# Edge-stage loads issued by ScalarE, one group ahead, in place of SyncE

## What was changed

SyncE's `edge_loads` goes (it stands in the kernel before, above). The same loads are issued by ScalarE inside its step. `over_steps` gets an argument `ahead`, so that ScalarE's step s also sees group s+1. In step s ScalarE first copies the sums of group s-2, then issues the loads of group s+1 (q; in layer 1 also the two row loads and the three window loads, each with its base read into a register), in layer 0 the coefficients of group s, and then goes on with its former work. The loads of group 0 come before the first step. The waits for the stored tables move from SyncE to ScalarE.

```diff
         eng.wait_ge(sem, n)
 
 
-def over_steps(eng, k, body, lag, look):
+def over_steps(eng, k, body, lag, look, ahead=0):
 
 
     def step(i, r):
 
-        body([Group(i, r - d, k) if not isinstance(i, int) or 0 <= i * TWELVE + r - d < NG else None for d in range(lag + 1)])
+        body([Group(i, r - d, k) if not isinstance(i, int) or 0 <= i * TWELVE + r - d < NG else None
+              for d in range(-ahead, lag + 1)])
     for t in range(LOOP[0] * TWELVE):
         step(0, t)
     too_far = look(eng) if isinstance(k, int) else None
...
-            def edge_loads(n):
-                L = layers[n]
...
-                all_passes(sp, lambda k: over_steps(sp, k, lambda gs: loads(gs[0]), 0, look_beyond))
             for c in range(NCH):
                 store_h(0, c)
             sp.wait_ge(q_rows_set, 1)
             sp.dma_start(q_short.rearrange("(c p e) -> p c e", p=PS, e=P), q_rows.rearrange("p (c e) -> p c e", e=P))\
               .then_inc(q_stored, 16)
-            sp.wait_ge(q_stored, 16)
-            sp.wait_ge(span_set, 4)
-            edge_loads(0)
             for c in range(NCH):
                 store_h(1, c)
-            edge_loads(1)
+            for u in range(NU):
+                store_p(u)
             left = N - (P - 1) * M
             rows = out[0:(P - 1) * M, :].rearrange("(p m) f -> p m f", m=M)
@@ -827,6 +753,47 @@
                 cq = CQ[n]
                 no = OUT[n].stop - OUT[n].start
+                def load_coefs(g):
+                    wait(act, L.Z_set, g.order() * 2 - 4)
+                    act.nop().then_inc(L.load_go, 1)
+                    tiles = slice(FULL * J, T) if g.tail else bass.ds(g.s * J, J)
+                    act.dma_start(coef0[:, g.b, 0:g.nj, :], edge[:, tiles, :]).then_inc(L.coef_in[g.b], 16)
+                def load_q(g):
+                    wait(act, L.block_set, g.tiles_before(n, -1))
+                    act.nop().then_inc(L.load_go, 1)
+                    act.dma_start(q_b[:, g.b], q_short[bass.ds(g.s * NPM * P, NPM * P)].rearrange("(i e) -> i e", e=P)
+                                  .partition_broadcast(P)).then_inc(L.q_in[g.b], 16)
+                def load_rows(g):
+                    b, ne = g.b, g.nj * P
+                    edges = slice(FULL * GE, EPAD) if g.tail else bass.ds(g.s * GE, GE)
+                    wait(act, L.apart_set, (g.order() - 2) * NSUB)
+                    act.nop().then_inc(L.load_go, 1)
+                    act.dma_start(rows_b[0:NREL, b, 0:ne], typ_short[edges].partition_broadcast(NREL)).then_inc(L.rows_in[b], 16)
+                    act.dma_start(rows_b[NREL:P, b, 0:ne], dst_short[edges].partition_broadcast(WS)).then_inc(L.rows_in[b], 16)
+                def load_pwin(g):
+                    wait(act, L.ex_done, g.order() - 2)
+                    act.nop().then_inc(L.load_go, 1)
+                    for i in range(NSUB):
+                        base = act.value_load(sub_bases[0:1, bass.ds(g.s, 1), i], min_val=0, max_val=NPAD)
+                        act.dma_start(att_tab[NREL:P, g.b, i, :, 0:KA],
+                                      p_table[bass.ds(base, WS), :].rearrange("p (a k) -> p a k", k=KA)).then_inc(L.pwin_in[g.b], 16)
+                def next_loads(g):
+                    if not g.tail:
+                        load_q(g)
+                    if n == 1:
+                        load_rows(g)
+                        load_pwin(g)
                 def attention(g):
                     act.wait_ge(L.score_set, g.order())
                     act.activation(score_r[:, 0:g.nj], score[:, 0:g.nj], ACT.Relu).then_inc(L.score_r_set, 1)
@@ -893,8 +860,13 @@
                     act.activation(o_sb[0:w, 0:hh, 0:no], o_ps[0:w, 0:hh, 0:no], ACT.Copy).then_inc(L.o_set, 1)
                 def step(gs):
-                    if gs[2]:
-                        copy_G(gs[2])
+                    if gs[3]:
+                        copy_G(gs[3])
+                    if gs[0]:
+                        next_loads(gs[0])
+                    gs = gs[1:]
+                    if n == 0 and gs[0]:
+                        load_coefs(gs[0])
                     if n == 1 and gs[0]:
                         one_hots(gs[0])
                     if n == 1 and gs[2]:
@@ -911,7 +883,8 @@
                 def one_pass(k):
                     if not isinstance(k, int):
                         act.wait_ge(L.moved_on, k * (2 + 2 * n))
-                    return over_steps(act, k, step, 2, look_beyond)
+                    next_loads(Group(0, 0, k))
+                    return over_steps(act, k, step, 2, look_beyond, 1)
                 all_passes(act, one_pass)
@@ -941,6 +914,8 @@
             act.wait_ge(high_set, NCH)
             act.wait_ge(consts_in, 16)
             act.wait_ge(windows_set, 11)
+            act.wait_ge(q_stored, 16)
+            act.wait_ge(span_max_set, 3)
             edge_copies(0)
             for c in range(NCH + 1):
                 node_rows(1, c)
@@ -950,6 +925,11 @@
             act.wait_ge(high_set, 2 * NCH)
             act.wait_ge(split_set, 2 * NCH)
             act.wait_ge(p_set, NU)
+            act.wait_ge(short_stored, 32)
+            act.wait_ge(p_stored, 16 * NU)
+            act.wait_ge(pad_done, 16)
+            act.wait_ge(tab_rel_set, 1)
             edge_copies(1)
```

## The program it belongs to

```python
h = jnp.maximum(_layernorm(x, axis=-1), 0.0)
x = x + _L0_gnn_ref(h, edge_index, edge_weight1, edge_attr_3, edge_attr_5, L0_gnn_W)
h = jnp.maximum(_layernorm(x, axis=-1), 0.0)
x = x + _L1_gnn_ref(h, L1_gnn_weight, L1_gnn_w_comp, L1_gnn_self_loop_weight, L1_gnn_A1_w, L1_gnn_A1_b,
                    L1_gnn_A2_w, L1_gnn_A2_b, L1_gnn_rel_emb, src, dst, edge_type_86)

# layer 0, for each of six (le, ln, lo) combinations
base = jnp.einsum('ijk,ei,emj->emk', CG[le, ln, lo], sh[le], feats[ln])
msg[lo] = msg[lo] + jnp.einsum('io,eik->eok', W[idx], base)
agg0 = jax.ops.segment_sum(msg[0].reshape(E, M), tgt, num_segments=N)

# layer 1
x = h[src]; y = h[dst]; c = w_comp[etype]
msg = jnp.einsum("eb,ebo->eo", c, jnp.einsum("ei,bio->ebo", x, weight))
x_hat = x @ A1_w.T + A1_b
y_hat = y @ A2_w.T + A2_b + rel_emb[etype]
a = jnp.tanh(jax.nn.relu(jnp.sum(x_hat * y_hat, axis=-1) / scale))
nei = jax.ops.segment_sum(a[:, None] * msg, dst, num_segments=N)
h_new = jnp.where((in_deg > 0)[:, None], nei + h[src[last_e]] @ self_loop_weight, 0)   # then relu
```

## Baseline

| | before |
|---|---|
| measured, median of 3 | 3134.74 us |
| span of the profiled execution | 4585.1 us |
| mean granted TensorE clock | 0.851 |
| PE / DVE / ACT / POOL busy | 3547.1 / 2643.6 / 1086.1 / 2308.6 us |
| POOL: first gather starts | 26.07 us |
| POOL: idle before the first gather of layer 1 | 55.98 us |
| POOL: pause between two gathers of a group | 0.30 us |
| second part of sum_edges in layer 1 (PE L717 x54) | 1.59 us |
| ScalarE's static loads before layer 0, start to start | 0.39 to 0.43 us |
| SyncE between coef and q issues in layer 0 | 1.4 to 2.9 us |

### Profiler output for the unedited kernel

One profiled execution on the slowest core, in us unless ns is written; L12 is line 12 of the kernel. 1 busy time (PEld: TensorE's weight loads), 2 busy tenths in 40 slices (PEclk: granted clock), 3 DMA queues, 4 the chain that ended last, 5 costly groups with the idle time before them and its releaser, 6 DMA issues.

```text
span 4585.1 us, 106735 instructions
## 1 busy us (share of the span) xinstructions
PE 3547.1 (77%) x41254; PEld 3028.1 (66%) x41254; DVE 2643.6 (58%) x3863; ACT 1086.1 (24%) x2563; POOL 2308.6 (50%) x2427
## 2 busy tenths in 40 slices
PE   3788888888888888886677777777777777777777
PEld 2677777777777777776566666666666666666666
DVE  5455555555555555555455556665556565655565
ACT  1111111111111111113233333333333333333333
POOL 5555555555555555553444444554445445445542
PEclk9899988888888989887788888888888888888887
DMA  3111111111111111111122222222222222222221
GB/s 103 21 22 20 20 21 20 20 20 21 21 20 20 21 21 20 20 21 54 36 37 37 39 41 37 38 41 38 38 37 40 39 38 41 38 37 37 41 38 36
DMA packets 216602, 150.08 MB, mean 33 GB/s; under 512 B 121048, under 2 KB 197255, under 8 KB 216073
## 3 DMA queue, kind: packets, MB, share of 16 engines
q0 software_dynamic: 77504, 39.84, 9.1%
q1 hardware_dynamic: 137992, 100.77, 8.8%
q10 hardware_dynamic: 576, 2.40, 0.1%
HBM read 134.57 MB, written 8.22 MB: 31 GB/s over the span
## 4 chain that ended last, share of the span: by engine, by line
PE 37%; issue 14%; another core or an unknown queue 1%; DVE 1%; ACT 1%; ACTq 0%; DVEq 0%
PE ps L636 20%; PE ps L717 7%; PE ps L649 5%; PE ps L675 2%; PE ps L699 1%; PE ps L687 1%; ACT p_left L846 0%; PE ps L599 0%; DVE room L1095 0%; DVE room L1010 0%; DVE p_left L1006 0%; ACT p_left L886 0%; DVE row_var L969 0%; DVE xg L1038 0%
## 5 line engine op out<-in xcount | busy, mean ns | idle before, releaser
L564 POOL DMA_INDIRECT xg<-h_table,idx x2422 | 2297.8, 949 | 2217.3 <-PE ps L717 1472.1
L636 PE MATMUL ps<-h,blocks 128*128 128x448 f32 x9856 | 2306.9, 391 | 44.4 <-DVE blocks L1024 34.4
L636 PEld LDWEIGHTS ps<-h,blocks 128*128 128x128 f32 x9856 | 1957.5, 203 | 262.2 <-issue 69.1
L1024 DVE TENSOR_TENSOR blocks<-scratch,ps 128x896 fp32r<-128x896 int16 x704 | 761.3, 1082 | 896.5 <-remote 875.1
L717 PE MATMUL ps<-room,xg 128*32 128x39 f32 (+2 forms) x21882 | 665.4, 259 | 289.5 <-issue 284.5
L717 PEld LDWEIGHTS ps<-room,xg 128*32 128x32 f32 x21882 | 547.9, 142 | 413.1 <-issue 397.3
L1033 DVE SCALAR_TENSOR_TENSOR scratch<-ramp_sb,scratch,ps 128x448 f32<-128x448 f32 x704 | 476.6, 677 | 552.0 <-remote 272.8
L649 PE MATMUL ps<-att_tab,p_left 128*128 128x49 bf16 x4689 | 260.2, 198 | 554.5 <-issue 552.3
L1095 DVE TENSOR_TENSOR room<-coef,ps 128x702 f32<-128x702 f32 (+1 forms) x522 | 606.7, 1204 | 4.9 <-DVE ps L1044 0.2
L649 PEld LDWEIGHTS ps<-att_tab,p_left 128*128 128x128 bf16 x4689 | 198.7, 105 | 610.7 <-issue 609.8
L1038 DVE TENSOR_REDUCE xg<-scratch 128x32 f32<-128x448 f32 x704 | 436.7, 620 | 25.7
(11 more groups left out here) (108 smaller groups left out, 1122.3 us busy)
## 6 DMA issues: line engine op xcount, KB each, us to landing
xg<-h_table,idx POOLq DMA_INDIRECT x2422
rows_b<-typ_short SPq DMA_DIRECT2D x130, 258.0 KB
scratch<-q_short SPq DMA_DIRECT2D x260, 96.0 KB
rows_b<-dst_short SPq DMA_DIRECT2D x130, 126.0 KB
coef<-in_edge_dram SPq DMA_DIRECT2D x130, 54.0 KB
att_tab<-p_table SPq DMA_DIRECT2D x393, 8.1 KB
p_table<-room SPq DMA_DIRECT2D x8, 297.0 KB
X<-in_x_dram SPq DMA_DIRECT2D x7, 224.0 KB, 4.4
```

The source lines that it names most:

```text
L564: pool.indirect_dma_start(xg[:, g.q, t - g.s * J, :], None, h_table[n], bass.IndirectOffsetOnAxis(ap=idx[:, t:t + 1], axis=0)).then_inc(L. ...
L636: last = pe.matmul(found_ps[b], blocks[:, b, c, :], h_2[:, a, c], start=(c == 0 and a == 0), stop=(c == NCH - 1 and a == 1))
L1024: dve.tensor_tensor(blocks[:, b], q_b[:, g.b, i, :].unsqueeze(1).broadcast_to([P, NCH, P]), block_ps.unsqueeze(2).broadcast_to([P, NCH, P] ...
```

## Timing with the edit

New time over old: 1.2499, so slower.

The changed kernel takes 3919.27 us (median of 4 runs, 3912.59 to 3924.23) against 3135.5 us: ratio 1.2499, 95% interval 1.2482 to 1.2517. It is 784 us slower, 6.0 us for each of the 131 groups of layer 1. The forecast was 3515 us, with a range up to 3820.

A forecast was written before the change was run, and what follows sets the result against it. GpSimd's gathers were taken as the bound, the group's chain just below; exposed loads less slack cost each of 131 layer-1 groups 2.6 to 5.6 us, likeliest 2.9 us, 380 us, on 3135 us: 3515 us, range 3220 to 3820.

The forecast's parts named there:

- the gathers on GpSimd set the time before: GpSimd, before the change: 2422 gathers at 1.25 us each, 3028 us in all; 11.9 us for a layer-1 group.
- the group's chain lies just below them: Layer 1, through TensorE, ScalarE and VectorE: about 10.5 us a group, some 1.4 us short of GpSimd's 11.9.
- Its last term: End of the layer-1 group's chain on TensorE: the second half of the edge matmuls, 1.6 us.
- the loads stand in layer 1's chain: ScalarE, layer 1: six issues with address arithmetic come behind the copy of the sums and ahead of the one-hot rows.
- How much of them is exposed: ScalarE, layer 1: 7 us or more of loads, perhaps 1 us hidden; 4 to 7 us exposed, less 1.4 us slack.
- groups with three looked-up tiles would absorb a part: Layer 1: these groups have some slack on ScalarE, so likeliest loss is 2.9 us a group, 380 us.
- layer 0 loses nothing: ScalarE, layer 0: two issues, about 3 us, come where it waits 8 to 10 us a group, costing nothing.
- The strongest way to be wrong: ScalarE issues in 0.4 us each, six cost 2.4 us and hide: about 3100 us; faster was given 0.09.

## Afterwards

### Why the prediction was wrong

The forecast was 3515 us with a range of 3220 to 3820; the kernel took 3919 us. The direction and the kind of mechanism held; the size failed. The step that failed is the time of ScalarE's sequencer that the loads leave exposed in a group: it was put at 4 to 7 us, with 2.9 us beyond the slack as likeliest, and the runs showed a pause of 8.1 us and 6.0 us beyond the slack.

The main cause: in layer 1 the three window loads of a group, each with its base read into a register, take 6.9 us of ScalarE's sequencer between the copy of the edge sums and the one-hot rows, in a chain that had about 2 us of slack. With the window loads alone back on SyncE the kernel took 3141 us, against 3135 us before and 3919 us with all loads on ScalarE.

- That the gathers on GpSimd set the time before, and the group's chain lies just below them: held. With the windows on SyncE GpSimd is 33% of the span in the chain of waits and TensorE 4%, though TensorE was busy nearly all of layer 1 too (1368 of 1400 us). The group's chain was put at 10.5 us against 11.9 us of gathers, 1.4 us of slack; the runs show about 2 us. Its last term, 1.6 us for 54 matmuls of the edge sums, was read where TensorE's granted clock was 0.50, the lower of its two levels, in the slow profiled execution; at 1.00 the same matmuls take 0.90 us. That error made the forecast longer, and so hid a part of the next one.
- That the loads stand in layer 1's chain: held. Eleven register reads added at that place to the kernel before, with no transfer changed, cost 465 us. Moving the window loads to the end of ScalarE's step, off that place, left 405 of the 784 us.
- How much of them is exposed: this step failed. The row of 5.17 us in which SyncE issued a group's three window loads was read as their whole cost; it starts at the first issue and leaves out the first register read, which is 0.9 us on ScalarE. ScalarE was also expected to be quicker, and for the windows it was slower: the same row is 5.90 us there. With the first read, q, rows and windows hold ScalarE's sequencer for 8.6 us in the changed kernel (3001.12 to 3009.73), and the pause they leave is 8.1 us, so some 0.5 us is hidden where 1 us was expected. The forecast took 4 to 7 us as exposed. For the q and row issues ScalarE is quick (0.27 to 0.39 us each), and they cost 6 us in all when they are alone; a window took 2.3 us there.
- That groups with three looked-up tiles would absorb a part, for which the forecast went from the 4.1 us in the middle of its range to 2.9 us a group: failed for the sum, which is the pause less the 2 us of slack. The steps with three did lose less: they went from 13.0 to 17.9 us and those with two from 10.7 to 18.0 us. But with the windows on SyncE the gathers ran without a break at 11.8 us a group as the mean of both kinds, so what counts is the mean of the two losses, 4.9 and 7.3 us, and that is the whole 6 us. In the changed kernel the additional lookups run while the loads are issued, and then TensorE waits all the same, 3.0 us in such a step and 5.2 us in the other.
- That layer 0 loses nothing: held within 6 us. ScalarE issued layer 0's loads in the kernel with the window loads back on SyncE too, and that kernel took 3141 us against 3135 us. Layer 1 starts at 1550 us of the trace of the changed kernel and at 1553 us of that one.
- The strongest way to be wrong was put as issues of 0.4 us each. It is true for q and rows and false for the windows: an issue with its base read from memory took 1.33 us, one with a fixed address 0.80 us, and with fixed addresses and no reads the kernel took 3315 us.

The Trainium skill ("DMA: Bandwidth & Descriptors", Issuing engines are not separate DMA queues) says that issuing from several engines saves only the sequencer's time, "which is usually small relative to the DMA itself". The first half agrees with the runs: with q and the row loads issued by ScalarE and the windows by SyncE, the time stayed within 6 us of the 3135 us. For the second half the traces have no time of the window loads themselves. What they show is that the sequencer's time was not small in this chain: 2.3 us for a load of 8.1 KB.

TensorE's granted clock fell too, from 1.00 between 1600 and 3000 us with the windows on SyncE to 0.85 in the changed kernel, where TensorE waits for ScalarE in each group. For the most part it is a follower, but it adds a little. After the pause of 5.2 us in the step with two looked-up tiles the second part of the edge sums ran at 0.50, the lower level, and took 1.59 us; in the step before it ran at 1.00 and took 0.91 us. Between 2000 and 3000 us a group takes 9.0 us on average from the start of the one-hot rows to the next copy in the changed kernel (clock 0.72 in that part), and 8.6 us with fixed addresses (clock 0.98). From these an estimate of the clock's part is 0.4 us a group, some 50 of the 784 us; no run shows it alone.

The profiled executions of the other kernels agree with their measured times within 4 us (3140.2 against 3141.1 with the windows on SyncE); only that of the kernel before is 1450 us longer. What caused its pauses wasn't tried.

### What to carry to other kernels

Before loads move to a computing engine, count its sequencer's time, register reads and address arithmetic included, from the start of the first read to the end of the last issue, and hold it against the slack of the chain at that place. An engine whose datapath is busy less than a third of the span can still have no room: at the end of ScalarE's step the same window loads cost 405 us, with ScalarE's datapath busy 31%. Loads whose address goes by the loop's counter went along cheaply here (6 us for three loads a group); those whose address is read from memory were better on the engine that had nothing else to do. Read the terms of a chain at the clock at which the kernel will run: 54 matmuls were 1.59 us in one trace and 0.90 us in another.

### What the runs showed of the hardware

- A load of 42 rows by 3 pieces (8.1 KB) with a register read from memory as its base held ScalarE's sequencer 2.3 us, of which 1.33 us were the issue; with a fixed base the issue took 0.80 us. Issuing a q load of 96 KB took 0.39 us, a row load of 258 KB 0.27 us: in these loads the number of bytes doesn't set the time of an issue.
- Eleven reads of a register from memory in a row took ScalarE's sequencer 6.2 us, 0.57 us each, and cost the kernel 465 us.
- In this trace the sequencer runs only a little ahead of the datapath: its work for the loads begins 0.1 us before the copy's main part (3001.12 against 3001.18), and 8.1 of 8.6 us show as idle time of the datapath.
